# One-hots of far edges stored pair by pair, in a four-stage network kernel on one NeuronCore

## What was changed

The one-hots are stored as (c q d): the two columns of a product lie side by side, so that both operands of a product are 128 contiguous elements. DVE now writes 1024 contiguous elements as runs of 2 (d), reads iotaQ, of 64 values each twice, again for each c, and reads farhi as a run of 2 elements that is repeated for 64 values before the next two come. In the product's result the meaningful elements are now those whose row and column have the same parity. odd_even, a 128x2 table of which rows are odd or even, is reduced out of ident; the 128x128 result is multiplied with it and summed over d. halfsel is set with other offsets, and two memsets clear the half that doesn't belong.

```diff
-        iotaQ = sb("iotaQ", [P, FQ, FARB // FAR_SIDE], BF16)
+        iotaQ = sb("iotaQ", [P, FQ, FAR_SIDE], BF16)
+        odd_even = sb("odd_even", [P, FAR_SIDE])
-        farhot = ... .rearrange("p (s k d q c) -> p s k d q c", s=2, k=2, d=FAR_SIDE, q=FQ)
+        farhot = ... .rearrange("p (s k c q d) -> p s k c q d", s=2, k=2, d=FAR_SIDE, q=FQ)
+        farboth = Y[:].rearrange("p t c -> p (t c)")[:, FQ:FQ + FQ * FAR_SIDE].rearrange("p (q d) -> p q d", q=FQ)
-        POOL_CONSTS = 19
+        POOL_CONSTS = 21
                 for k, part in enumerate((farhi, farlo)):
-                    shape = [P, FAR_SIDE, FQ, FARB // FAR_SIDE]
+                    shape = [P, FARB // FAR_SIDE, FQ, FAR_SIDE]
                     v.tensor_tensor(farhot[:, n % 2, k], bc(iotaQ[:].unsqueeze(1), shape),
-                                    bc(part[...].rearrange("p (d c) -> p d c", d=FAR_SIDE).unsqueeze(2), shape),
+                                    bc(part[...].rearrange("p (c d) -> p c d", d=FAR_SIDE).unsqueeze(2), shape),
                                     ALU.is_equal).then_inc(far_made, 1)
-            for n in range(FAR_SIDE):
-                st(v.tensor_copy(farcnt[n * FQ:(n + 1) * FQ], ps[5][n * FQ:(n + 1) * FQ, n * FQ:(n + 1) * FQ]))
+            st(v.tensor_reduce(odd_even[:], ident[:].rearrange("p (q d) -> p d q", d=FAR_SIDE), AX.X, ALU.add))
+            st(v.tensor_tensor(farboth, ps[5][:, 0:FAR_SIDE * FQ].rearrange("p (q d) -> p q d", q=FQ),
+                               bc(odd_even[:].unsqueeze(1), [P, FQ, FAR_SIDE]), ALU.mult))
+            st(v.tensor_reduce(farcnt, farboth, AX.X, ALU.add))
-                    high, low = (farhot[:, n % 2, k, :, :, c].rearrange("p d q -> p (d q)") for k in range(2))
+                    high, low = (farhot[:, n % 2, k, c].rearrange("p q d -> p (q d)") for k in range(2))
                     ins = t.matmul(ps[5][:, 0:FAR_SIDE * FQ], high, low, start=False, stop=False, skip_group_check=True)
-            const(q.iota(iotaQ[:], [[1, FQ], [0, FARB // FAR_SIDE]], ...))
+            const(q.iota(iotaQ[:], [[1, FQ], [0, FAR_SIDE]], ...))
                 for n in range(FAR_SIDE):
-                    const(q.affine_select(out=halfsel[:, k], ..., base=k - n * P, pattern=[[-1, P]], channel_multiplier=2))
+                    const(q.affine_select(out=halfsel[:, k], ..., base=k - n, pattern=[[-1, P]], channel_multiplier=1))
+                const(q.memset(halfsel[:, k, 1 - k:P:2], 0.0))
```

## The computation

```python
src = concatenate([edge_index[0], loops]); dst = concatenate([edge_index[1], loops])
e = leaky_relu(a_src[src] + a_dst[dst], 0.2)
ee = exp(e - segment_max(e, dst)[dst])
alpha = ee / (segment_sum(ee, dst)[dst] + 1e-16)
agg = segment_sum(h[src] * alpha[:, :, None], dst)
```

## Where the time went without the edit

| | us |
|---|---|
| median of 3 runs | 1483.09 |
| lowest, highest | 1475.94, 1490.27 |
| the profiled execution's own time | 1493.23 |
| its span, first to last instruction | 1491.5 |

### Profiler output for the unedited kernel

How to read it: one execution, slowest core, us unless ns; L and a number is a source line. 1 busy time by engine, 2 the same in 40 slices (tenths; PEclk the granted TensorE clock), 3 DMA queues, 4 the chain that set the end, 5 groups by cost and what they waited for, 6 DMA issues and landing times. The chain is left out here.

```text
span 1491.5 us, 17658 instructions
## 1 busy us (share of the span) xinstructions
PE 1040.7 (70%) x5396; PEld 676.2 (45%) x5396; DVE 1067.2 (72%) x2095; ACT 484.8 (33%) x872; POOL 552.3 (37%) x541
## 2 busy tenths in 40 slices
PE   2449999542531579999989999949713259998870
PEld 1338888432110355656655665637503124443430
DVE  5887888867689666766676676663578968887763
ACT  4345555322322111111111101122303037776660
POOL 2000000200010377777777777200000046777761
PEclk9559999855665589999999997955655569999995
DMA  8321332000000000000000011000000203333314
GB/s 212 73 50 58 92 99 75 25 1 0 1 0 0 17 7 6 6 6 6 6 6 6 6 6 6 3 0 0 22 0 23 79 16 121 123 122 101 120 47 148
DMA packets 46674, 63.25 MB, mean 42 GB/s; under 512 B 31697, under 2 KB 35665, under 8 KB 46097
## 3 DMA queue, kind: packets, MB, share of 16 engines
q1 hardware_dynamic: 30480, 53.77, 12.0%
q0 software_dynamic: 16128, 8.68, 3.9%
HBM read 45.29 MB, written 17.12 MB: 42 GB/s over the span
## 5 line engine op out<-in xcount | busy, mean ns | idle before, releaser
L1845 PE MATMUL ps<-Y 128*128 128x128 bf16 x1024 | 258.3, 411 | 4.4 <-DVE Y L1182 4.4
L1853 PE MATMUL ps<-arena 128*128 128x320 f32 x640 | 207.6, 453 | 34.0 <-DVE arena L1221 34.0
L1982 POOL DMA_INDIRECT arena<-token_rows,pick_from x92 | 92.6, 1007 | 291.1 <-issue 290.8
L1969 POOL DMA_INDIRECT hS<-src_rows,hS x160 | 177.5, 1109 | 59.1 <-issue 48.5
L1845 PEld LDWEIGHTS ps<-Y 128*128 128x128 bf16 x1024 | 147.7, 146 | 102.7 <-issue 17.7
L1670 PEld LDWEIGHTS ps<-dn,hS 128*128 128x128 f32 x1280 | 177.8, 215 | 19.8 <-ACT hS L1386 5.9
L1971 POOL DMA_INDIRECT hS<-dst_rows,hS x160 | 163.9, 1024 | 48.7 <-issue 48.7
L1670 PE MATMUL ps<-dn,hS 128*128 128x64 f32 x1280 | 176.8, 296 | 0.0
L1513 ACT ACTIVATE XC<-iotaP,hS 128x128 f32<-128x128 f32 x160 | 49.0, 389 | 377.4 <-DVE hS L1201 377.4
L1853 PEld LDWEIGHTS ps<-arena 128*128 128x128 f32 x640 | 127.3, 202 | 87.5 <-DVE arena L1221 43.7
L1386 ACT ACTIVATE hS<-ps,ub 128x512 f32<-128x512 f32 x160 | 103.1, 684 | 139.4 <-PE ps L1660 139.4
(11 more groups left out here) (394 smaller groups left out, 1427.3 us busy)
## 6 DMA issues: line engine op xcount, KB each, us to landing
arena<-expert_rows SPq DMA_DIRECT2D x23, 890.0 KB, 4.7
expert_rows<-arena SPq DMA_DIRECT2D x8, 890.0 KB, 4.5
arena<-in_up SPq DMA_DIRECT2D x16, 349.0 KB, 5.8
pick_out<-zerob SPq DMA_DIRECT2D x2, 2048.0 KB, 16.0
hS<-src_rows,hS POOLq DMA_INDIRECT x160, 2.6
hS<-dst_rows,hS POOLq DMA_INDIRECT x160, 2.4
arena<-in_dn SPq DMA_DIRECT2D x8, 192.0 KB, 5.7
arena<-token_rows,pick_from POOLq DMA_INDIRECT x92, 2.4
```

The source lines that it names most:

```text
L1845: ins = t.matmul(ps[5][:, 0:FAR_SIDE * FQ], high, low, start=False, stop=False, skip_group_check=True)
L1853: ins = t.matmul(ps[6 + k][:, 0:16 * MSG], onehot[:, half, c], spread[:, half, c, k * 16:(k + 1) * 16, :].rearrange("p w m -> p (w m)"), s ...
L1969: q.indirect_dma_start(gsrc[:, half, c], None, src_rows, bass.IndirectOffsetOnAxis(ap=ei[:, half, 0, c:c + 1].bitcast(U32), axis=0)).then_ ...
```

## On the chip

The edit saved 1.1% of the run time.

The kernel after takes 1473.5 us (median of 20 runs), the kernel before 1488.6 us beside it (median of 20): the ratio is 0.9886, 95% interval 0.9851 to 0.9921. That is faster by a little over 1%, inside the range, with 1464 forecast. The ratio leaves out slow executions, those over 1.5% above the fastest of their kernel, and the medians count them. The profiled execution of after has a span of 1469.9 us; that of before had 1491.5.

The account below looks back on a forecast made before the run. POOL's gathers were taken to pace the loop, lengthened by DVE's two-input instructions. Terms of -15 (loop), -5.5 (last block), +0.5, +0.5 and -0.3 gave -19.8, say -19 us: 1464 us, range 1450 to 1490.

Parts of the forecast that it names:

- What bounds the loop: In the loop over blocks, POOL's gathers set the pace, at least 19.92 us a block; faster PE only lengthens DVE's gather waits.
- L1845, now L1849: Far products on PE: eight take 0.86 us in place of 2.02; worth nothing by itself while POOL paces.
- L1182, now L1184: One-hots on DVE: length unchanged at 0.689 us, upper bound 1.22 us.
- rival C: DVE's one-hots slow to 1.06 or 1.22 us and hold gathers longer; 1530 to 1580 us; chance 0.14.
- The loop: Gathers lock to unbroken DVE rounds, three gathers to two rounds; 0.8 us saved in each of 19 blocks, 15 us.
- B: Rival in the loop: the gathers' lock doesn't hold, POOL's pace stays or worsens; 1477 to 1491 us; chance 0.22.
- D: Rival on PE: idling lowers its clock, a block takes 24.4 us; about 1528 us; chance 0.07.
- E: Rival in the loop: hardly any gather is lengthened any more; beyond -27 us, under 1456 us; chance 0.05.
- The last block: Behind the last gathers PE's end counts: 16 to 17.5 us in place of 22.0, saving 5.5 us.
- Before the loop: Eight far steps beside the first block's gathers get shorter and unbroken, which may lengthen a few gathers: +0.5 us.
- After the loop: Two copies (0.48 us) go; two reduces and a product, near 0.3 us each, come: +0.5 us.
- At the start: POOL's iotaQ shrinks from 512 to 128 elements, two half-row memsets come: between -0.8 and +0.6, taken as -0.3 us.

Follow-up runs that it names:

- e5: The kernel after with a DVE memset of 592 fp32 elements behind each far step of the loop; 1450.9 us (6 runs), ratio 0.9741.
- e8: The kernel after with PE given only the loop over the 20 sure blocks, without the branches over unused blocks; 1468.5 us (one run).
- e9: The kernel after with the changes of e5 and e8 together; 1460.4 us, ratio 0.9823.
- e6: The kernel after with PE making each far product of the loop four times; 1502.1 us (one run).
- e10: The kernel before, old layout, with a DVE memset of 592 fp32 elements behind each far step of the loop; 1463.6 us, ratio 0.9834.
- e2: The kernel after with PE making each far product of the loop three times; 1470.7 us (one run).

## Looking back

### Why the prediction was right, point by point

**What bounds the loop: right.** POOL went on unbroken, and DVE turned its waits for PE into waits for gathers, 110.4 / 19 = 5.8 us a block (6.5 to 6.7 forecast). DVE's block took 15.4 us, not 14.5: its L1203, for which it idles 9.3 us in 19 blocks, was not counted, and accounts for most of that.

**L1845, now L1849: right in kind, and less than forecast.** Eight products take 0.61 us with the clock up, not the 0.86 of the earlier trace rows; that figure misread the row. A load of the earlier trace rows takes 0.098 us, and so does one of L1849, but in both traces they overlap and follow each other every 0.056 us; 0.43 us is the merged length of four. Nothing hung on it, as DVE's 2.00 stood above either.

**L1182, now L1184: right.** 684 ns for the re-read pair. The rule of section 5.2 of the Trainium skill's Vector Engine (DVE) Microarchitecture Reference, which would have given an estimated 1.04 us and rival C, doesn't hold for this operand: all 256 one-hots lie between 675 and 708 ns. Section 5.2 took its figures on 4-byte streams; what section 5.1 asks for fits the trace.

**The loop: right.** 21.22 us a block (21.2 forecast, 19.9 to 22.7 as bounds), (21.22 - 22.03) x 19 = -15.4 us for -15. The gathers lose 1.24 us a block (325.6 - 300.8 over 20 blocks), where the sum had 1.3. The lock that I read off three rounds of before holds in nearly all rounds of after; 112 of the 120 with a far step last 2.00 us:

```profile
684.97 0.94 POOL L1976 DMA_INDIRECT hS<-dst_rows,hS  x1 [0.30 <-issue]
...
686.20 1.06 PE L1849 MATMUL ps<-Y 128*128 128x128 bf16 x8
686.22 1.04 POOL L1974 DMA_INDIRECT hS<-src_rows,hS  x1 [0.30 <-issue]
...
687.57 1.10 POOL L1976 DMA_INDIRECT hS<-dst_rows,hS  x1 [0.30 <-issue]
688.97 0.94 POOL L1974 DMA_INDIRECT hS<-src_rows,hS  x1 [0.30 <-issue]
...
692.71 0.61 PE L1849 MATMUL ps<-Y 128*128 128x128 bf16 x8
```

B falls with that. C falls with 684 ns. D came in its harmless form, as stretches of after show where a block begins (length, busy time of PE, PEld, DVE, ACT and POOL, granted clock, DMA share, GB/s):

```profile
684.00:688.00 4.00, 4.00 (x14) 2.83 (x15) 4.00 (x7) 0.00 (x0) 3.09 (x4) 0.50 0.06 5
688.00:694.00 6.00, 6.00 (x38) 4.20 (x38) 5.54 (x9) 0.00 (x0) 4.60 (x5) 0.85 0.07 7
```

After PE had stood still the granted clock is 0.50 (1.2 GHz) until about 688 us and 0.85 on the mean over the next 6 us; PE catches up, and DVE loses 0.5 us once. E, which I gave 0.05, was not what this change did. The median of e5, 1450.9 us, lies in E's range.

**The last block: right about PE, the term mis-sized for the path.** PE ended 16.25 us behind the last L1211 (16.5 forecast), 5.8 earlier. But from the last L1211 to the copy of the sums it went from 22.10 to 19.13 us, -3.0 in place of -5.5. I had taken PE's end for the copy's start; behind it came the branch of L144, which was covered in the kernel before and which I hadn't looked for. e8 gives those 2.9 us back.

**Before the loop:** from the first gather to the first block's copy 22.40 to 21.99 us, -0.4 for +0.5. The twelve profiled executions lie between 21.99 and 22.50, so neither figure is clear of their scatter; a lengthening of 0.5 us isn't there. **After the loop:** from the copy to ScalarE's next square root 12.79 to 13.67 us, +0.9 for +0.5:

```profile
957.09 0.28 DVE L1239 TENSOR_REDUCE odd_even<-ident 128x2 f32<-128x128 f32 x1
...
957.74 0.29 DVE L1242 TENSOR_REDUCE Y<-Y 128x64 f32<-128x128 f32 x1
958.12 1.06 PE L1874 MATMUL ps<-Y,halfsel 128*128 128x32 f32 x4 [4.96 <-DVEq L1243]
```

The three instructions cost what was forecast; the rest is PE, which has idled and needs 1.06 us for four products where it took 0.63: its granted clock is 0.51 there (956 to 960 us), and was 1.00 before (968 to 972 us). **At the start:** +0.2 for -0.3, since iotaQ takes only 0.20 us less for a quarter of its elements and the two memsets come on top:

```profile
15.79 0.83 POOL L1916 IOTA iotaQ<- 128x128 bf16 x1
...
17.92 0.15 POOL L1923 MEMSET halfsel<- 128x64 f32 x1
```

Sum by the profiles: -15.4 - 3.0 - 0.4 + 0.9 + 0.2 = -17.7, forecast -19. The ratio's 1.14% of 1488.6 is -17, the medians differ by 15. The spans of the two profiled executions differ by 21.6, and what the terms leave over lies where other runs differ as much without the change: the first gather came 6.8 us later in after (511.71 for 504.94 us; over the twelve it lies between 504.94 and 513.45, with either layout), and the stage behind the loop took 229.8 us for 238.9 at another granted clock (see e9). That the sum comes within 3 us of the medians is therefore in part luck. The forecast of 1464 lay 9.5 us low: 5.5 by the median of only three runs from which it was taken, and 4 by terms, of which the mis-sized last block is 2.5.

### What to carry to other kernels

When an engine that never waits sets the pace, look at what stretches its single instructions, and in what rhythm: here the length of DVE's round against 1.245 us decided the loop's period; a long enough pause made it shorter, leaving the far steps out made it longer, and the layout was only one way of changing that round. When a backlog goes, look for what it was hiding behind its end, the sequencer's own branches too.

### What the runs showed of the hardware

- A gather that begins more than 0.12 us ahead of the end of a two-input instruction of DVE, and behind its start, ends 0.82 us behind that instruction's end (699.59 + 1.40 = 700.99, for an end at 700.17); any other takes 0.94 us, the few exceptions counted above aside. Those that begin in a memset's last 0.1 us end at the same distance behind the L1224 that follows. The Trainium skill's SBUF — State Buffer, in "SBUF: two separate sides", tells of an exclusive lock between the two engines, for DVE instructions with two SBUF inputs too where the GpSimd instruction reads SBUF; the fixed 0.82 us agrees with that. Under "A bandwidth-pool intuition that's wrong" it tells of a release about 115 ns behind DVE's end; no row here shows when a gather is let go, only when it ends. It tells also that DVE can be the one held; no row here shows that, as 159 of the 160 L1223 of after take 0.87 to 0.89 us beside any gather, and the other 0.93.
- A jump of PE's sequencer over unused blocks takes 2.20 (e6) to 2.96 us (e10) in the nine traces where it stands as one such instruction, the same of DVE 0.056 us. In e2 it takes 0.21 us; why it varies stays open.
- Eight products of 128x128 with operands 16 bytes apart take 2.02 us and follow each other every 0.23 us (687.05 on, in before); with contiguous operands they take 0.61 us, one every 0.056 us (692.71 on, in after), and 1.06 us, one every 0.107, at a granted clock of 0.50 (686.20 on).
- The instruction behind a memset overlaps it more: L1224 shows 0.76 us there in place of 0.88, and a memset of 220 elements lengthened the round by 0.11 us, one of 400 by 0.30, one of 592 by 0.50.
- POOL's iota of 128 elements in runs of two takes 0.83 us, of 512 in runs of eight 1.03.
